# Token rows spread on chip, projection weights in three parts, a second load queue and new engine orders in a vision-transformer layer

## The chip, the cores and the metric

The kernel runs on the 8 cores of one Trainium2 chip. Each core takes 8 of the 64 images and works alone, with no exchange between cores. The metric is the device time in microseconds of the slowest core, so lower is better.

## The reference, cut to what matters

```python
# tokens: 36 patches of 768 numbers an image, plus one class token, width 256
z = _layernorm(patches, ln1_g, ln1_b)
z = einsum('bnp,pe->bne', z, W_proj) + b_proj
z = _layernorm(z, ln2_g, ln2_b)
h = concatenate([cls, z], axis=1) + pos_emb          # 37 tokens an image
# causal attention with a distance penalty, 16 heads of 16
x = _layernorm(h); Q, K, V = x @ Wq.T + bq, x @ Wk.T + bk, x @ Wv.T + bv
attn = softmax(Q K^T / 4 masked, minus |i - j|)
h = h + (attn @ V) @ Wo.T + bo
# feed-forward: rows and weights quantised to int8, multiplied, scaled back
h = h + int8_matmul(_layernorm(h), ffn_rhs)
```

## The kernel before, in words

A core's 296 token rows are cut into three tiles of 2, 3 and 3 images (74, 111 and 111 rows), and for attention into four blocks of two images. All five engines run orders written out by hand: each instruction waits on semaphores and stays where it is written, so an engine whose next instruction waits does nothing that stands behind it. The names below are the functions of the kernel; the number in brackets is the tile or the block.

**The stages of a tile.** `moments(1, t)` and `variance(1, t)` on DVE take mean and variance of the raw patches (`xr`). `log_variance` and `root_guess` on ACT make a first guess at the root, and a few one-column steps on DVE refine it (`patch_root`, `patch_error`, `patch_deviation`, which ends in `musig`). `proj(t, part)` on PE multiplies the transposed patches `xg` (patches `xc` times the gain, by DVE for tile 0 and by POOL for tiles 1 and 2) with the projection weights `wraw`. `norm_rows(t)` transposes `musig` on PE, `musig_evac(t)` copies it out on ACT, and `centre(t)` adds the mean's part to the projection. Then `moments(2, t)`, `gain2`, `newton_error(2, t)`, `newton(2, t)` and `tokens(t)` give the token rows `h`, and `moments(3, t)` to `norm3(t)` the normalised rows `hn`. Moments number 4 belong to the feed-forward.

**Attention.** `ht(t)` transposes `hn`; `k`, `q` (by tile) and `v` (by block) are products on PE that ACT copies out (`k_evac` in four instructions, `q_evac` in two, `v_evac` in two). `score(b)` needs q and k of its images; DVE takes `row_max(b)` and `shifted(b)`, ACT `exponentials(b)`; `pt(b)` transposes the probabilities, `pv(b)` multiplies with v, DVE divides (`totals`, `attn_norm`), `ot(b)` transposes back, `wo(t)` is the output product.

**The end.** `output_sums` on ACT sums the output weights; POOL makes centred weights of them (`centred_weights`), then the quantised feed-forward weights (`ffn_quotients`), then the residual rows (`residual_rows`, `hb`), which `deviation(t)` on DVE needs. Quantising, `qt`, `ff` and `finish` end the kernel, and each tile is stored.

**Loads.** All loads are issued by SP in one queue, in this order: constants (93 KB), xr 0, xc 0, two halves of the projection weights, the bias row, xr 1, xc 1, the token rows (448 KB: four 256-wide rows repeated for 112 partitions), xc 2, xr 2, attention weights, feed-forward weights. `WARM_UP` is a count of matmuls on a tile of ones ahead of the first projection.

## Time and profile before

| what | value |
|---|---|
| device time, median of 3 runs | 68.45 us (67.79 to 69.36) |
| profiled execution, slowest core (core 2) | span 66.1 us |
| spans of the eight cores | 62.2 to 66.1 us |
| PE / DVE / ACT / POOL busy share | 75% / 53% / 43% / 40% |
| HBM read | 4.50 MB |

A span runs from a core's first to its last instruction. The device time holds a little more: the median stands 68.45 - 66.1 = 2.35 us above the span of the profiled execution's slowest core, and this is taken as what lies around a span. The times of two executions of this kernel differ by up to 1.6 us. In the timeline one line is a run of like instructions, given with the start of the first and the time to the end of the last; a float32 matmul shows as two records of PE.

### The profile page before, as it was taken

What the parts mean: (1) busy time and instruction counts of PE and PEld (TensorE: products, weight loads), DVE (VectorE), ACT (ScalarE), POOL (GpSimd) and SP (SyncE); (2) the same over time, 40 slices, a digit from 0 to 9 for tenths busy, and PEclk for the clock granted to TensorE, in tenths of its full rate; (3) what the DMA queues carried; (4) which work ended last, traced back from release to release, by engine and by line L of the source; (5) the groups of instructions that cost most, each with busy time, mean ns of one, the idle gap of its engine ahead of it and who ended that gap; (6) DMA issues with size and microseconds to landing.
All of it is one profiled execution on the core that took longest, in us unless ns stands there. A gap on an engine that the chain in (4) does not pass through costs nothing.

```text
span 66.1 us, 1791 instructions; the slowest of 8 cores (62.2 to 66.1 us)
## 1 busy us (share of the span) xinstructions
PE 49.3 (75%) x536; PEld 36.9 (56%) x536; DVE 35.0 (53%) x123; ACT 28.6 (43%) x89; POOL 26.6 (40%) x54
## 2 busy tenths in 40 slices
PE   1995006998699987878969997999997999646000
PEld 1994005642446455366939976989896776423000
DVE  0050075371275699678759045174744278888340
ACT  3400003000515026668993699556459813774000
POOL 4979500006691000199000000004998886366300
PEclk9999955559955999999999999999999999999955
DMA  0597999999980000000000000000000000000113
GB/s 0 123 153 153 337 281 267 225 267 226 335 319 35 5 0 0 0 15 0 0 0 0 0 10 0 0 0 10 0 15 0 5 0 0 0 0 0 50 38 101
DMA packets 2138, 4.91 MB, mean 74 GB/s; under 512 B 257, under 2 KB 818, under 8 KB 2130
## 3 DMA queue, kind: packets, MB, share of 16 engines
q1 hardware_dynamic: 2130, 4.81, 28.2%
q8 instruction: 4, 0.07, 0.5%
q14 instruction: 4, 0.03, 0.2%
HBM read 4.50 MB, written 0.31 MB: 73 GB/s over the span
## 4 chain that ended last, share of the span: by engine, by line
PE 44%; issue 13%; DMA 12%; ACT 8%; DVE 8%; POOL 5%; SPq 2%; DVEq 2%; POOLq 1%; ACTq 0%
PE ps L587 17%; DMA wraw<-w_proj 12%; PE ps L635 6%; PE ps L693 5%; PE ps L646 3%; PE ps L714 3%; PE ps L605 3%; POOL err L312 2%; ACT KK L394 2%; PE ps L623 2%; PE ps L597 2%; PE ps L666 1%; ACT guess L368 1%; DVE hn L882 1%; PE ps L678 1%
## 5 line engine op out<-in xcount | busy, mean ns | idle before, releaser
L587 PE MATMUL ps<-wraw,xg 128*111 128x256 f32 (+1 forms) x36 | 12.8, 509 | 4.6 <-DMA wraw<-w_proj 4.6
L587 PEld LDWEIGHTS ps<-wraw,xg 128*111 128x111 f32 (+1 forms) x36 | 7.5, 225 | 8.6 <-issue 6.5
L363 ACT ACTIVATE logv<-mv,epsc 111x1 f32<-111x1 f32 (+1 forms) x9 | 2.5, 291 | 9.4 <-DVE mv L800 9.3
L270 POOL TENSOR_SCALAR frnd<-ft,fscale 128x256 f32<-128x256 f32 x2 | 1.0, 483 | 13.9 <-DVE fscale L991 13.9
L635 PE MATMUL ps<-hT,wa 128*128 128x111 f32 (+1 forms) x48 | 6.0, 276 | 0.7 <-ACT hT L385 0.7
L635 PEld LDWEIGHTS ps<-hT,wa 128*128 128x128 f32 x48 | 5.6, 191 | 1.0 <-issue 0.8
L279 POOL TENSOR_TENSOR xg<-xc,consts_sb 128x666 f32<-128x666 f32 x2 | 2.6, 1300 | 7.4 <-DMA xc<-x_cols 7.4
L739 PE MATMUL ps<-ones 128*128 128x128 f32 x24 | 4.5, 368 | 1.4 <-POOL ones L317 1.4
L739 PEld LDWEIGHTS ps<-ones 128*128 128x128 f32 x24 | 4.3, 281 | 1.4 <-issue 1.4
L646 PE MATMUL ps<-wa,hT 128*64 128x128 f32 x64 | 4.5, 281 | 0.5 <-ACT KK L394 0.5
L892 DVE TENSOR_REDUCE mx<-ps 101x16 f32<-101x592 f32 x4 | 3.1, 775 | 3.3 <-PE ps L666 3.2
L693 PE MATMUL ps<-V,pT 128*64 128x34 f32 (+1 forms) x128 | 4.6, 213 | 0.0
L693 PEld LDWEIGHTS ps<-V,pT 128*64 128x64 f32 (+1 forms) x128 | 4.5, 126 | 0.1
L394 ACT ACTIVATE KK<-ps,bkm,consts_sb 128x111 f32<-128x111 f32 (+1 forms) x12 | 4.2, 439 | 0.5 <-PE ps L635 0.5
L646 PEld LDWEIGHTS ps<-wa,hT 128*64 128x64 f32 x64 | 3.6, 136 | 0.9 <-issue 0.6
L786 DVE BATCH_NORM_STATS2 st<-xr 111x6 f32<-111x384 f32 (+1 forms) x6 | 3.0, 549 | 1.6 <-DMA xr<-x_rows 1.6
L378 ACT ACTIVATE musig_t<-ps 2x111 f32<-2x111 f32 (+1 forms) x3 | 0.7, 247 | 7.1 <-PE ps L597 7.1
L678 PE MATMUL ps<-consts_sb,probs 101*128 101x101 f32 x32 | 3.6, 255 | 0.1
L714 PE MATMUL ps<-woc,oT 128*111 128x257 f32 (+1 forms) x12 | 3.3, 395 | 0.4 <-ACT oT L447 0.4
L902 DVE TENSOR_TENSOR probs<-ps,mx 101x592 f32<-101x592 f32 x4 | 3.1, 774 | 0.7 <-DVE mx L892 0.5
L412 ACT ACTIVATE probs<-probs 101x592 f32<-101x592 f32 x4 | 2.9, 714 | 1.3 <-DVE probs L902 1.3
L286 POOL TENSOR_SCALAR wmean<-wsum 128x2 f32<-128x2 f32 x1 | 0.2, 235 | 7.7 <-ACT summed L466 7.7
(111 smaller groups left out, 102.0 us busy)
## 6 DMA issues: line engine op xcount, KB each, us to landing
wraw<-w_proj SPq DMA_DIRECT2D x2, 384.0 KB, 8.4
wa<-w_attn SPq DMA_DIRECT2D x1, 768.0 KB, 13.8
xr<-x_rows SPq DMA_DIRECT2D x2, 336.0 KB, 11.3
xc<-x_cols SPq DMA_DIRECT2D x2, 333.0 KB, 11.3
tokr<-token_rows SPq DMA_DIRECT2D x1, 448.0 KB, 12.1
wa<-w_attn SPq DMA_DIRECT2D x1, 256.0 KB, 13.7
ft<-ffn_t SPq DMA_DIRECT2D x1, 256.0 KB, 13.9
xr<-x_rows SPq DMA_DIRECT2D x1, 240.0 KB, 4.1
```

Source lines behind the costliest of these rows:

```text
L394: act.activation(KK[:, c, imgs(t), e, :], ps[:, bank_of["k", t, 0], c * ROWS[t]:(c + 1) * ROWS[t]] .rearrange("p (i n) -> p i n", n=TOKENS ...
L412: act.activation(e, e, ACT.Exp, scale=EXP_SCALE).then_inc(s_exp, 1)
L587: mm = pe.matmul(ps[0:PROJ_COLS[t], bank_of["proj", t, 0], 0:D], xg[t][:, k, :], wraw[:, k, :], start=(k == 0), stop=(t == 0 and k == KC - 1))
L635: mm = pe.matmul(ps[:, k_bank, c * ROWS[t]:(c + 1) * ROWS[t]], wa[:, which, k, c * P:(c + 1) * P], hT[:, k, imgs(t), 0:TOKENS], start=(k = ...
L646: mm = pe.matmul(ps[SLOT * e:SLOT * (e + 1), k_bank, a * P:(a + 1) * P], hT[:, k, 2 * b + a, :], wa[:, 2, k, e * P:(e + 1) * P], start=(k ...
L678: mm = pe.transpose(ps[:, k_bank, s * P:s * P + SPAN], probs[0:SPAN, b % 2, head:head + 2, :].rearrange("p e n -> p (e n)"), ident[0:SPAN, ...
L693: mm = pe.matmul(ps[rows, OUT_BANK, pair * PAIR:(pair + 1) * PAIR], pT[:, b % 2, c, s, rows], V[:, 2 * b + a, pair, :, :].rearrange("p e d ...
L714: mm = pe.matmul(ps[0:ROWS[t], k_bank, 0:D + 1], oT[:, c, imgs(t), :].rearrange("p i n -> p (i n)"), woc[:, c, :], start=(c == 0), stop=(c ...
L739: pe.matmul(ps[:, SCORE + 3, 0:P], ones[:], ones[:], start=True, stop=True)
L786: stats_at[n, t] = mark(dve.bn_stats(st1[0:r, t, k, :], xr[t][0:r, k * (PATCH_DIM // 2):(k + 1) * (PATCH_DIM // 2)]))
L892: max_at[b] = mark(dve.tensor_reduce(top, S, AX.X, ALU.max))
L902: dve.tensor_tensor(probs[0:SPAN, b % 2, :, 0:TOKENS].rearrange("p (s m) n -> p s m n", s=GROUPS), S, top.unsqueeze(3).to_broadcast([SPAN, ...
```

## The change

1. The 448 KB of `token_rows` go. In their place come one row of 3 x 256 numbers (`row_vecs`: bias, gain, output bias) and 39 rows of 368 numbers (`pos_rows`, 56 KB). Two matmuls spread them over the 112 rows (`spread_rows`: 512 columns from one row of ones; `position_rows`: 256 columns), and two copies on ACT bring them to `spread` and `pos`. POOL's addition that made `pos` goes.
2. The constants become `small` (128 x 21) and `tables` (128 x 165). These two, `row_vecs` and `pos_rows` are loaded by ACT's queue. SP's queue starts with xr 0, xc 0, then three parts of the projection weights, then xr and xc of tiles 1 and 2, then the attention weights in three loads (q and k, v, output).
3. A projection runs in three parts of four float32 records each in place of two of six, and the gained patches `xg` are made in three instructions a tile.
4. Behind the 12 warm-up matmuls and the two spreading matmuls stand 8 more (`WARM_ON`).
5. PE, DVE and ACT run in new orders: on PE `ht(0)` stands ahead of the last part of tile 2's projection, and behind it each tile's k, q and score follow one another; `output_sums` on ACT moves from ahead of `ht_evac(0)` to behind `q_evac(2)`.

```diff
+WARM_UP, WARM_ON = 12, 8
+VEC_BANK, POS_BANK = 3, 2
...
-    PE_ORDER = ([("proj", 0), ("proj", 1), ("proj", 2), ("ht", 0), ("k", 0), ("v", 0), ("ht", 1), ("q", 0), ("k", 1)]
+    PE_ORDER = ([("proj", 0), ("proj", 1), ("proj", 2), ("ht", 0), ("k", 0), ("q", 0), ("score", 0), ("v", 0)]
...
-            sp.dma_start(consts_sb[:], consts).then_inc(s_const, 16)
+            def load_attention(first, last):
+                return sp.dma_start(wa[:, first:last].rearrange("p w k d -> p (w k d)"),
+                                    w_attn[:, first * DC * D:last * DC * D])
+
             load_rows(0)
             load_columns(0)
-            for part in range(2):
-                half = KC // 2
-                sp.dma_start(wraw[:, half * part:half * (part + 1), :].rearrange("p k d -> p (k d)"),
-                             w_proj[:, half * part * D:half * (part + 1) * D]).then_inc(s_wproj[part], 16)
-            sp.dma_start(rowv[:], row_vecs).then_inc(s_rowv, 16)
-            load_rows(1)
-            load_columns(1)
-            sp.dma_start(tokr[:].rearrange("p a d -> p (a d)"), token_rows).then_inc(s_tokr, 16)
-            load_columns(2)
-            load_rows(2)
-            sp.dma_start(wa[:, 0:3].rearrange("p w k d -> p (w k d)"), w_attn[:, 0:3 * DC * D]).then_inc(s_wqkv, 16)
-            sp.dma_start(wa[:, 3].rearrange("p k d -> p (k d)"), w_attn[:, 3 * DC * D:]).then_inc(s_wo, 16)
+            for part in range(PARTS):
+                sp.dma_start(wraw[:, CHUNKS * part:CHUNKS * (part + 1), :].rearrange("p k d -> p (k d)"),
+                             w_proj[:, CHUNKS * part * D:CHUNKS * (part + 1) * D]).then_inc(s_wproj[part], 16)
+            for t in range(1, TILES):
+                load_rows(t)
+                load_columns(t)
+            load_attention(0, 2).then_inc(s_wqk, 16)
+            load_attention(2, 3).then_inc(s_wv, 16)
+            load_attention(3, 4).then_inc(s_wo, 16)
...
-                pool.tensor_tensor(xg[t][:], xc[t][:], sm[:, G1:G1 + KC].unsqueeze(2).to_broadcast([P, KC, ROWS[t]]),
-                                   ALU.mult).then_inc(s_xg[t], 1)
+                for part in range(PARTS):
+                    ks = slice(CHUNKS * part, CHUNKS * (part + 1))
+                    pool.tensor_tensor(xg[t][:, ks, :], xc[t][:, ks, :],
+                                       sm[:, G1:G1 + KC][:, ks].unsqueeze(2).to_broadcast([P, CHUNKS, ROWS[t]]),
+                                       ALU.mult).then_inc(s_xg[t], 1)
...
+            act.dma_start(sm[:], small).then_inc(s_small, 16)
+            act.dma_start(rowv[:].rearrange("p a d -> p (a d)"), row_vecs).then_inc(s_rowv, 16)
+            act.dma_start(posr[:], pos_rows).then_inc(s_posr, 16)
+            act.dma_start(tables_sb[:], tables).then_inc(s_tables, 16)
...
+            def spread_evac():
+
+                act.wait_ge(s_spread_mm, 1)
+                act.activation(spread[:].rearrange("p a d -> p (a d)"), ps[0:MAXR, VEC_BANK, :],
+                               ACT.Copy).then_inc(s_spread, 1)
+
+            def pos_evac():
+                act.wait_ge(s_pos_mm, 1)
+                act.activation(pos[:], ps[0:MAXR, POS_BANK, 0:D], ACT.Copy).then_inc(s_pos, 1)
...
+            spread_evac()
+            pos_evac()
             log_variance(1, 0)
             root_guess(1, 0)
             musig_evac(0)
             sc_evac()
+            log_variance(2, 0)
+            root_guess(2, 0)
             log_variance(1, 1)
             root_guess(1, 1)
-            log_variance(2, 0)
-            musig_evac(1)
-            root_guess(2, 0)
+            log_variance(3, 0)
+            root_guess(3, 0)
             log_variance(1, 2)
             root_guess(1, 2)
+            musig_evac(1)
...
+            def spread_rows():
+
+                pe.wait_ge(s_rowv, 16)
+                pe.matmul(ps[0:MAXR, VEC_BANK, :], ones[0:1, 0:MAXR], rowv[:, G2:BO + 1, :].rearrange("p a d -> p (a d)"),
+                          start=True, stop=True).then_inc(s_spread_mm, 1)
+
+            def position_rows():
+
+                pe.wait_ge(s_posr, 16)
+                pe.matmul(ps[0:MAXR, POS_BANK, 0:D], posr[:, 0:MAXR], posr[:, MAXR:], start=True,
+                          stop=True).then_inc(s_pos_mm, 1)
+
+            def warm(count):
+                for _ in range(count):
+                    pe.matmul(ps[:, SCORE, 0:P], ones[:], ones[:], start=True, stop=True)
...
-            for _ in range(WARM_UP):
-                pe.matmul(ps[:, SCORE + 3, 0:P], ones[:], ones[:], start=True, stop=True)
+            warm(WARM_UP)
+            spread_rows()
+            position_rows()
+            warm(WARM_ON)
             proj(0, 0)
             proj(0, 1)
             norm_rows(0)
+            proj(0, 2)
             centre(0)
+            pe.wait_ge(s_spread, 1)
             proj(1, 0)
+            proj(1, 1)
             norm_rows(1)
-            proj(1, 1)
+            proj(1, 2)
             centre(1)
             proj(2, 0)
+            proj(2, 1)
             norm_rows(2)
-            proj(2, 1)
+            ht(0)
+            proj(2, 2)
...
-            scaled_patches()
             moments(1, 0)
             variance(1, 0)
+            scaled_patches()
             patch_mean(0)
             patch_root(0)
             patch_error(0)
             patch_deviation(0)
+            moments(2, 0)
+            variance(2, 0)
+            halves(2, 0)
+            gain2(0)
+            newton_error(2, 0)
+            newton(2, 0)
             moments(1, 1)
```

Three places of the orders follow, each before and then after. The first is DVE behind tile 0's `patch_deviation`; rows with 111 belong to tile 1, rows with 74 to tile 0, and `BN_STATS st<-xr` are `moments(1, t)`, `st<-ps` `moments(2, t)`, `st<-h` `moments(3, t)`.

```order
L786 BN_STATS st<-xr 111x6 x2
L800 BN_AGGR mv<-st 111x2
L830 TENSOR_SCALAR musig<-mv 111x1
L831 TENSOR_SCALAR eps<-mv 111x1
L832 TENSOR_SCALAR var<-mv 111x1
L839 TENSOR_SCALAR sig<-guess,var,consts_sb 111x1
L794 BN_STATS st<-ps 74x6
L845 TENSOR_SCALAR err<-sig,guess 111x1
L800 BN_AGGR mv<-st 74x2
L851 TENSOR_SCALAR musig<-err,sig 111x1
```

```order
L848 BN_STATS st<-ps 74x6
L854 BN_AGGR mv<-st 74x2
L861 TENSOR_SCALAR minus_half<-mv,eps 74x1
L923 SCALAR_TENSOR_TENSOR hg<-ps,mv,spread 74x256
L870 TENSOR_SCALAR err<-guess,minus_half 74x1
L876 TENSOR_SCALAR rstd<-err,guess 74x1
L840 BN_STATS st<-xr 111x6 x2
L932 SCALAR_TENSOR_TENSOR h<-hg,rstd,pos 74x256
L854 BN_AGGR mv<-st 111x2
L848 BN_STATS st<-h 74x6
L884 TENSOR_SCALAR musig<-mv 111x1
L885 TENSOR_SCALAR eps<-mv 111x1
```

Tile 1's patch statistics (`BN_STATS st<-xr 111x6`) stood first and now stand behind tile 0's second normalisation, up to its `rstd`; its `musig` comes another 12 rows behind them, behind tile 0's third statistics.

The second is ACT, from `log_variance` of tile 1's patches (before) and from the same instruction (after) on; `musig_t<-ps 2x111` is `musig_evac(1)`, the last `logv<-mv,epsc 111x1` ahead of it (after) is tile 2's.

```order
L363 ACTIVATE logv<-mv,epsc 111x1
L368 ACTIVATE guess<-logv 111x1
L363 ACTIVATE logv<-mv,eps 74x1
L378 ACTIVATE musig_t<-ps 2x111
L368 ACTIVATE guess<-logv 74x1
L363 ACTIVATE logv<-mv,epsc 111x1
L368 ACTIVATE guess<-logv 111x1
```

```order
L378 ACTIVATE logv<-mv,epsc 111x1
L383 ACTIVATE guess<-logv 111x1
L378 ACTIVATE logv<-mv,epsc 74x1
L383 ACTIVATE guess<-logv 74x1
L378 ACTIVATE logv<-mv,epsc 111x1
L383 ACTIVATE guess<-logv 111x1
L403 ACTIVATE musig_t<-ps 2x111
```

`musig_evac(1)` stood ahead of tile 2's log and guess and now stands behind them.

The third is PE from the end of the projections on; `L635` (now `L680`) are the q and k products in matmuls of 74 or 111 columns, `L646` (now `L693`) v, `L659` and `L666` (now `L706` and `L713`) the score.

```order
L623 MATMUL ps<-consts_sb,hn 128x74 x2
L635 MATMUL ps<-hT,wa 128x74 x4
L646 MATMUL ps<-wa,hT 64x128 x8
L623 MATMUL ps<-consts_sb,hn 128x111 x2
L635 MATMUL ps<-hT,wa 128x74 x4
L635 MATMUL ps<-hT,wa 128x111 x4
L659 MATMUL ps<-decayb,rep 101x148 x4
L666 MATMUL ps<-KK,Q 37x74 x16
L623 MATMUL ps<-consts_sb,hn 128x111 x2
L635 MATMUL ps<-hT,wa 128x111 x12
```

```order
L650 MATMUL ps<-sc,musig_t 111x256
L680 MATMUL ps<-hT,wa 128x74 x8
L706 MATMUL ps<-decayb,rep 101x148 x4
L713 MATMUL ps<-KK,Q 37x74 x16
L693 MATMUL ps<-wa,hT 64x128 x8
L668 MATMUL ps<-tables_sb,hn 128x111 x2
L680 MATMUL ps<-hT,wa 128x111 x8
L706 MATMUL ps<-decayb,rep 101x148 x4
L713 MATMUL ps<-KK,Q 37x74 x16
```

Before, v of block 0, `ht(1)` and k of tile 1 stood between k of tile 0 and the first score; now nothing but q of tile 0 does, and the same pattern comes back for tiles 1 and 2.

## Rows read from the trace of the kernel before

**Rows 1.** Spans and mean granted clock of two cores.

```profile
...
core 2: 66.1 us, clock 0.897
core 3: 62.2 us, clock 0.966
...
```

**Rows 2.** The page's slices, granted TensorE clock, core 2.

```profile
...
PEclk9999955559955999999999999999999999999955
...
```

**Rows 3.** Core 2, busy time by stretch: engines, clock, DMA share, GB/s.

```profile
2.50:5.00 2.50, 2.50 (x15) 2.50 (x15) 0.95 (x4) 0.00 (x0) 2.14 (x4) 1.00 1.00 154
```

**Rows 4.** Timeline of core 2 up to tile 0: start, us, engine, line.

```profile
4.81 1.06 PE L739 MATMUL ps<-ones 128*128 128x128 f32 x8
...
10.44 4.55 PE L587 MATMUL ps<-wraw,xg 128*98 128x256 f32 x10 [4.58 <-DMA wraw<-w_proj]
...
14.72 1.30 POOL L279 TENSOR_TENSOR xg<-xc,consts_sb 128x666 f32<-128x666 f32 x1 [7.25 <-DMA xc<-x_cols]
...
17.07 0.62 PE L605 MATMUL ps<-sc,musig_t 2*74 2x256 f32 x2 [0.73 <-ACT sc L374]
...
19.10 1.02 DVE L786 BATCH_NORM_STATS2 st<-xr 111x6 f32<-111x384 f32 x2 [0.34 <-DMA xr<-x_rows]
```

**Rows 5.** The same timeline of core 3.

```profile
1.41 5.46 PE L739 MATMUL ps<-ones 128*128 128x128 f32 x24 [1.41 <-POOL ones L317]
...
8.72 2.49 PE L587 MATMUL ps<-wraw,xg 128*98 128x256 f32 x10 [1.85 <-DMA wraw<-w_proj]
...
13.28 0.62 PE L605 MATMUL ps<-sc,musig_t 2*74 2x256 f32 x2 [0.73 <-ACT sc L374]
```

**Rows 6.** Core 2, busy time in the three stretches behind tile 0's centring.

```profile
17.69:27.59 9.90, 9.37 (x34) 5.34 (x34) 7.55 (x33) 3.66 (x16) 2.17 (x6) 0.83 0.21 76
27.59:49.56 21.97, 19.77 (x383) 17.52 (x383) 12.81 (x33) 15.21 (x44) 7.47 (x13) 1.00 0.02 4
49.56:66.10 16.54, 9.18 (x82) 6.37 (x80) 9.33 (x34) 6.94 (x24) 8.71 (x20) 0.90 0.07 19
```

**Rows 7.** Timeline of core 2: steps of a normalisation chain.

```profile
10.65 0.30 ACT L363 ACTIVATE logv<-mv,epsc 74x1 f32<-74x1 f32 x1 [8.31 <-DVE mv L800]
...
11.42 0.27 DVE L839 TENSOR_SCALAR sig<-guess,var,consts_sb 74x1 f32<-74x1 f32 x1 [0.49 <-ACT guess L368]
...
12.11 0.21 DVE L851 TENSOR_SCALAR musig<-err,sig 74x1 f32<-74x1 f32 x1
...
17.91 0.42 DVE L794 BATCH_NORM_STATS2 st<-ps 74x6 f32<-74x256 f32 x1
```

**Rows 8.** Timeline of core 2: evacuations of k, v and q.

```profile
29.75 1.33 ACT L394 ACTIVATE KK<-ps,bkm,consts_sb 128x74 f32<-128x74 f32 x4 [0.46 <-PE ps L635]
...
31.64 0.79 ACT L405 ACTIVATE V<-ps 64x256 f32<-64x256 f32 x2
...
32.77 0.54 ACT L433 ACTIVATE Q<-ps,consts_sb 128x74 f32<-128x74 f32 x2
...
33.35 1.45 ACT L394 ACTIVATE KK<-ps,bkm,consts_sb 128x111 f32<-128x111 f32 x4
...
33.66 0.43 PE L659 MATMUL ps<-decayb,rep 37*101 37x148 bf16 x4 [0.41 <-ACT Q L433]
```

**Rows 9.** The page's group of the exponentials, mean in ns.

```profile
L412 ACT ACTIVATE probs<-probs 101x592 f32<-101x592 f32 x4 | 2.9, 714 | 1.3 <-DVE probs L902 1.3
```

**Rows 10.** Timeline of core 2: POOL ahead of the first deviation.

```profile
27.82 0.23 POOL L286 TENSOR_SCALAR wmean<-wsum 128x2 f32<-128x2 f32 x1 [7.74 <-ACT summed L466]
...
30.42 1.04 POOL L294 TENSOR_SCALAR ob<-tokr,bmean 112x256 f32<-112x256 f32 x1
...
45.32 0.48 POOL L270 TENSOR_SCALAR frnd<-ft,fscale 128x256 f32<-128x256 f32 x1 [13.86 <-DVE fscale L991]
...
50.74 0.72 POOL L303 TENSOR_TENSOR hb<-hb,ob 74x256 f32<-74x256 f32 x1
...
52.42 0.42 DVE L935 TENSOR_TENSOR dev<-ps,hb 74x256 f32<-74x256 f32 x1 [1.87 <-PE ps L714]
```

More of the change, by code:

```diff
@@ L47 @@
 N_MASKS = TOKENS
+PARTS = 3
+CHUNKS = KC // PARTS
+POS_ROWS = TOKENS + 2
+BP, G2, BO = 0, 1, 2
 SC = 96
@@ L89, in build_program @@
     rep = sb("rep", [P, SPAN], BF16)
-    rowv = sb("rowv", [1, D])
-    tokr = sb("tokr", [MAXR, 4, D])
+    rowv = sb("rowv", [1, 3, D])
+    posr = sb("posr", [POS_ROWS, MAXR + D])
+    spread = sb("spread", [MAXR, 2, D])
     pos = sb("pos", [MAXR, D])
@@ L154, in build_program @@
     res = sb("res", [P, TILES, D])
-    s_rowv, s_const, s_tokr = sem("s_rowv"), sem("s_const"), sem("s_tokr")
-    s_wproj = [sem("s_wproj0"), sem("s_wproj1")]
-    s_wqkv, s_wo, s_ffn = sem("s_wqkv"), sem("s_wo_load"), sem("s_ffn")
+    s_rowv, s_small, s_tables, s_posr = sem("s_rowv"), sem("s_small"), sem("s_tables"), sem("s_posr")
+    s_wproj = [sem(f"s_wproj{part}") for part in range(PARTS)]
+    s_wqk, s_wv, s_wo, s_ffn = sem("s_wqk"), sem("s_wv_load"), sem("s_wo_load"), sem("s_ffn")
     s_xc = [sem(f"s_xc{t}") for t in range(TILES)]
@@ L293, in centred_weights @@
                                        ALU.add).then_inc(s_woc, 1)
-                step(pool.tensor_scalar(ob[:], tokr[:, 3, :], bmean[:, 0:1], None, ALU.add))
+                pool.wait_ge(s_spread, 1)
+                step(pool.tensor_scalar(ob[:], spread[:, 1, :], bmean[:, 0:1], None, ALU.add))
             def residual_rows(t):
@@ L464, in output_sums @@
                     act.wait_ge(s_wsum, c + 1)
[L465 to L466 removed]
+                act.wait_ge(s_spread, 1)
+                act.activation(summed[0:MAXR, :], spread[:, 1, :], ACT.Copy, accum_out=bsum[:]).then_inc(s_wsum, 1)
+            spread_evac()
+            pos_evac()
             log_variance(1, 0)
@@ L575, in proj @@
                     bank("proj", t, 0)
-                    pe.wait_ge(s_xg[t], 1)
                     if t == 0:
                         pe.wait_ge(s_proj_rows, 3)
+                pe.wait_ge(s_xg[t], part + 1)
                 if t == 0:
                     pe.wait_ge(s_wproj[part], 16)
-                for k in range(part * KC // 2, (part + 1) * KC // 2):
+                for k in range(part * CHUNKS, (part + 1) * CHUNKS):
                     if t == 0 and k == KC - 1:
@@ L584, in proj @@
                         pe.wait_ge(s_sel, 1)
-                        pe.matmul(ps[SC:SC + 2, bank_of["proj", 0, 0], 0:D], sel[:], rowv[:, 0:D], start=False,
+                        pe.matmul(ps[SC:SC + 2, bank_of["proj", 0, 0], 0:D], sel[:], rowv[:, BP, :], start=False,
                                   stop=False, skip_group_check=True)
@@ L753, in _ @@
             for kind, i in PE_ORDER:
-                if kind == "proj":
+                if kind == "proj" or (kind, i) == ("ht", 0):
                     continue
@@ L856, in scaled_patches @@
                 dve.wait_ge(s_xc[0], 16)
-                dve.tensor_tensor(xg[0][:, :, 0:ROWS[0]], xc[0][:],
-                                  sm[:, G1:G1 + KC].unsqueeze(2).to_broadcast([P, KC, ROWS[0]]),
-                                  ALU.mult).then_inc(s_xg[0], 1)
+                for part in range(PARTS):
+                    ks = slice(CHUNKS * part, CHUNKS * (part + 1))
+                    dve.tensor_tensor(xg[0][:, ks, 0:ROWS[0]], xc[0][:, ks, :],
+                                      sm[:, G1:G1 + KC][:, ks].unsqueeze(2).to_broadcast([P, CHUNKS, ROWS[0]]),
+                                      ALU.mult).then_inc(s_xg[0], 1)
             def gain2(t):
```

123 lines of the change are left out of this document (59 added, 64 removed), and 5 rows, old and new, of the table PE_ORDER.

## Prediction

> **What bounds the kernel now.** I read the list of cores first, then the timelines, last the busy time by stretch. The slowest core spans 66.1 us and the fastest 62.2 [rows 1], and the timelines show where the 3.9 us lie. In core 2 `centre(0)`, the last step of tile 0's projection, ends at 17.07 + 0.62 = 17.69 [rows 4]; in core 3 it ends at 13.90 [rows 5]. From there to the end core 2 takes 66.1 - 17.69 = 48.4 us and core 3 takes 62.2 - 13.9 = 48.3. So the kernel is a start that differs by core, up to a mark I call C (17.69 or 13.90), and a fixed chain of 48.4 us behind it, set by the orders of the engines.
>
> The start is made by loads and clock. In core 2 the first projection begins at 10.44, when the weights land; its ten records take 4.55 us where core 3 needs 2.49 from 8.72 on [rows 4, 5]. The granted clock is half (1.2 GHz) in those slices of core 2 [rows 2], after an idle PE from 4.81 + 1.06 = 5.87 to 10.44. Core 3 idled 1.85 us, from 6.87 to 8.72, and its records ran at the full rate.
>
> The chain behind C has three stretches [rows 6]: 9.90 us to the end of `centre(2)`, 21.97 to the first `ot`, 16.54 to the end. In the middle one PE is busy 19.77 of 21.97, so PE idles 2.2 there: it is bound by PE's work, and whatever makes PE wait is added nearly whole.
>
> **The start after the change.** Loads: ahead of the first weights stood 93 + 240 + 222 KB; the first half, 384 KB, landed at 10.44 less a hop. Now 240 + 222 KB and a third of 256 KB stand on SP's queue and 152 KB on ACT's, 870 KB in place of 939, and one issue of 0.4 us ahead of them is gone. Core 2's weights would come some 0.7 us sooner, at 9.7; the second and third parts come while the first is multiplied. The 56 + 3 KB in place of 448 KB help only what lands later (xr 2, xc 2), and I give that nothing: xr 2 was there at 19.10 at the latest [rows 4], and the new order asks for it later than that (below).
>
> Here a rule and a row meet. In core 2 the DMA engines are 1.00 busy from 2.5 to 5.0 us while they move 154 GB/s [rows 3], so there is no idle engine for a second queue to use. The Trainium skill, DMA: Bandwidth & Descriptors, under "Issuing engines are not separate DMA queues", says that loads started by several engines share the same 16 DMA engines and that only issue time is saved. By that rule the four small loads delay the large ones as if they stood in the same queue, and the time is the 9.7 above; if they ran beside them for free it would be some half a microsecond less, which the warm-up below covers.
>
> PE: the 12 old warm-ups end at 5.87 in core 2 and at 1.41 + 5.46 = 6.87 in core 3. Behind them now come `spread_rows` (four times the columns of a warm-up of two records; at 1.06 / 8 = 0.13 or a little less a record, about 0.95 us), `position_rows` (0.47) and 8 warm-ups (16 records, 1.9): 3.3 us. So PE is free at 9.2 to 10.2, later than the first weights on a core like 3, and busy up to there, which holds the clock at full. From the first record to C core 3 took 13.90 - 8.72 = 5.2; `norm_rows(0)` now lies inside the projection, which saves 0.3. C comes at 9.2 + 4.9 = 14.1 to 10.2 + 4.9 = 15.1; I take **C = 14.6**. The slowest core gains 3.1 us there, a core like 3 loses 0.7.
>
> **From C to the end of `centre(2)`.** Times from C. `moments(2, 0)` starts at 0.2 and lasts 0.42 [rows 7]; with the variance, log and guess (0.77 from log to the step of DVE that uses the guess [rows 7]) and two steps of refinement, `newton(2, 0)` is out at 2.1. Only now come `moments(1, 1)` (1.02 [rows 4], to 3.2), `tokens(0)` (as long as a 256-column `moments`, 0.4 to 0.5, to 3.7), `moments(3, 0)` and variance (to 4.4), and tile 0's third guess (0.1 + 0.77 + a step), behind which `patch_deviation(1)` stands: `musig` of tile 1 is out at 5.6. Before, its statistics ran while tile 0 was still projected. PE has done `proj(1, 0)` and `proj(1, 1)` by 1.9 (8 records of 0.23, from 2.49 less a tail over nine); POOL's part of `xg` is there (core 2 had xc 1 at 14.72 [rows 4], and a third of 1.30 is 0.43). PE waits 3.8 us for `norm_rows(1)`.
>
> Next `moments(1, 2)` (to 6.8), `norm3(0)` (7.2), variance (7.4), and on ACT log and guess of tile 2 ahead of `musig_evac(1)` (to 8.4). PE did `norm_rows(1)` and `proj(1, 2)` by 7.0 and waits again for `centre(1)`, 8.5 to 9.1. Then eight records (1.9), `norm_rows(2)` and `ht(0)` (0.3 each), four records (0.95), `centre(2)` (0.6): 13.1. The stretch was 9.9: **+3.2**. That hn of tile 0 is ready at 7.2 (before 9.1) buys nothing, since `ht(0)` stands at 11.3.
>
> **From there to the first `ot`.** Times from the end of `centre(2)`. PE's work is 19.77 less `ht(0)`: 19.4. What has changed is what PE does while ACT copies k and q out. Five waits [rows 8, 9]:
> - `score(0)`: k is done at 1.0, q at 2.05; ACT copies k from 1.2 (1.33), then q (0.54) to 3.05, and the score starts 0.35 behind it (32.77 + 0.54 to 33.66): 1.35 idle.
> - `k(1)`: `v(0)` ends at 5.1; ACT takes v (0.79), then `ht_evac(1)` (about 0.4, an estimate from half of v's), to 6.4; k starts at 6.6, `ht(1)` had ended at 5.4: 1.2 idle.
> - `score(1)`: q of tile 1 done at 8.6; ACT has k (1.45), `exponentials(0)` (0.71) and q (0.6) in a row from 7.8: to 10.5, score at 10.75: 2.15 idle.
> - `k(2)` behind v_evac(1) and ht_evac(2): 0.8 idle.
> - `score(2)` behind k and q of tile 2, 2.05 of copies from 0.15 after k: 1.5 idle.
>
> Sum 7.0, so 19.4 + 7.0 = 26.4 in place of 21.97: **+4.4**. Before, v of another block and k or q of another tile filled each of these waits.
>
> **The end.** `output_sums` (four ACT steps and their reads, about 1.8 with the sum row) now ends 20.4 into that stretch, 6.0 ahead of the first `ot`. POOL then needs 30.42 + 1.04 - 27.82 = 3.64 for the centred weights and 50.74 + 0.72 - 45.32 = 6.14 for the feed-forward weights and tile 0's residual rows [rows 10]: 10.0 with hops, so `hb` of tile 0 comes 4.0 behind the first `ot`. `deviation(0)` came 52.42 - 49.56 = 2.86 behind it. It now waits 1.1, and `totals(3)`, `attn_norm(3)` and with them `ot(3)` and the last `wo` are queued behind it on DVE: **+1.1**. Bounds: 0 if DVE's later steps absorb it, 1.3.
>
> **The clock.** A PE that idles 3.8 us behind 1.9 us of work is near core 2's 4.57 us of idle, which was followed by half clock, and above core 3's 1.85, which was not. At half clock `proj(1, 2)` is hidden in the wait for `centre(1)`, but the eight records behind it cost 1.9 more. I take 0.6; the ends are 0 and 3 (a second drop in the waits of the attention).
>
> **Sum.** 14.6 + 13.1 + 26.4 + 17.6 + 0.6 = 72.3 us of span for the slowest core. With the 2.35 by which the median stands above the profiled span: **74.6 us**, against 68.45. Copies out of PSUM for `spread` and `pos` (ACT, at about 7 to 8 us, when it has no work), the three-part `xg` and the ACT queue's issues cost nothing: the warm-ups cover them; without that cover they would cost about 1 us at C.
>
> **The rivals.**
> - The chain behind C stays at 48.4 and only the start changes: 14.6 + 48.4 + 2.35 = 65.3, faster. For it: two of the three causes in the slowest core's start go (load, clock), and hn of tile 0 is earlier. Against: the waits above follow from rows and in-order engines. It holds if PE has `musig(1)` by C + 2. 0.07.
> - The first stretch is as I say and the attention costs nothing, because other gaps close: 65.3 + 3.2 = 68.5, no change. Against: PE idled only 2.2 in the whole stretch, so there is nothing to close. 0.06.
> - The clock falls twice or stays half through the first scores: +3 in place of +0.6, 77.0. Speaking for it: PE waits in eight places. 0.15.
> - The forecast, 71 to 76: 0.72.
>
> **How the numbers follow.** Slower takes the forecast and the third rival, 0.87; within 2% (which is also about what a measurement of this kernel can tell from no change) is 0.06; faster 0.07. The range runs from 71.0 (C at 14.1, no clock loss, no POOL wait, and a quarter of the waits smaller than worked out) to 77.2 (C at 15.1, the second clock drop).
>
> **What would show it.** In the changed profile: C between 14 and 15 on all cores, at full clock up to it; PE waiting 3 to 4 us at `norm_rows(1)` with DVE's `musig` as the releaser, and again for `musig_t` of tile 1; waits of 1 to 2 us at the first three scores, released by the copy of q; `deviation(0)` waiting for POOL's `hb`. From C to the end should stand 56 to 58 us. It is wrong if `musig(1)` is ready soon after C, if the copies of k and q run at another pace, or if the loads land so much sooner that C falls far below 14, which the 20 warm-ups forbid.

## The result: 82.96 us, against a forecast of 74.6

The changed kernel takes 82.96 us (median of 5 runs, 82.06 to 84.08), against 68.45 before (67.79 to 69.36). The ratio of the fast executions alone (82.06 and 82.82 of these five) to those of before is 1.2105, with a 95% interval from 1.1912 to 1.2297; medians below are over all executions. It is slower, as forecast, but by 14.5 us instead of 6.2, and outside the range.

The profiled execution took 82.06 us. The list of cores, which answers [rows 1], gives span and mean granted clock:

```profile
...
core 2: 75.4 us, clock 0.845
...
core 7: 80.3 us, clock 0.766
...
```

Seven cores span 75.4 to 77.4 us, and one 80.3. Over the 40 core spans of the five runs the median is 77.0, a quarter is over 80.9 and the longest is 82.3. So there is a typical core, and in every run at least one of the eight is some 3 to 5 us worse.

The page's slices of the granted clock (2.0 us each) of core 7, which answer [rows 2]:

```profile
...
PEclk9999999996555579995555555555569999999965
...
```

and of core 2 (1.9 us each):

```profile
...
PEclk9999999857965559999999659998579999998555
...
```

Core 7 holds the full rate (2.4 GHz) up to 18 us, is at half rate or near it in the slices from 18 to 30 and again from 36 to 60. Core 2 holds it up to 13, loses it from there to 19 and from 21 to 28, and then for some 4 to 6 us at a time, around 43 and 53. The slices up to the first projection are at full rate in both, which before they were not in core 2.

The three stretches behind C in core 7, which answer [rows 6]; in the same order as there: length, then busy time of PE, its weight load, DVE, ACT and POOL, then clock, DMA share and GB/s:

```profile
14.72:30.51 15.79, 11.78 (x36) 6.62 (x35) 10.08 (x41) 3.79 (x15) 2.45 (x8) 0.68 0.16 54
30.51:64.26 33.75, 28.64 (x382) 25.37 (x382) 12.42 (x31) 16.66 (x47) 7.36 (x14) 0.65 0.01 2
64.26:80.30 16.04, 9.11 (x80) 6.29 (x80) 9.34 (x34) 6.55 (x23) 8.66 (x20) 0.89 0.07 21
```

They were 9.90, 21.97 and 16.54. The first two lengthened by 5.9 and 11.8 us at a clock of 0.68 and 0.65; the third is 0.5 shorter.

The timeline of PE in core 7 (start, length, engine, line, and in brackets the idle time before it with its releaser), which answers [rows 4, 5]:

```profile
7.76 2.05 PE L633 MATMUL ps<-ones 128*128 128x128 f32 x16
9.65 1.89 PE L614 MATMUL ps<-wraw,xg 128*98 128x256 f32 x8
...
14.10 0.62 PE L650 MATMUL ps<-sc,musig_t 2*74 2x256 f32 x2 [0.62 <-ACT sc L399]
14.65 1.98 PE L614 MATMUL ps<-wraw,xg 128*111 128x256 f32 x8
20.63 0.53 PE L642 MATMUL ps<-tables_sb,musig 111*2 111x111 f32 x2 [4.00 <-DVE musig L905]
21.09 2.04 PE L614 MATMUL ps<-wraw,xg 128*111 128x256 f32 x4
23.15 1.16 PE L650 MATMUL ps<-sc,musig_t 2*111 2x256 f32 x2
24.23 3.75 PE L614 MATMUL ps<-wraw,xg 128*111 128x256 f32 x8
...
33.87 0.43 PE L706 MATMUL ps<-decayb,rep 37*101 37x148 bf16 x4 [1.42 <-ACT Q L458]
...
37.28 3.73 PE L680 MATMUL ps<-hT,wa 128*128 128x111 f32 x16 [0.97 <-ACT hT L410]
42.18 0.70 PE L706 MATMUL ps<-decayb,rep 37*101 37x148 bf16 x4 [1.17 <-ACT Q L458]
...
49.93 3.72 PE L680 MATMUL ps<-hT,wa 128*128 128x111 f32 x16 [0.60 <-ACT hT L410]
54.59 0.70 PE L706 MATMUL ps<-decayb,rep 37*101 37x148 bf16 x4 [0.94 <-ACT Q L458]
```

C is 14.10 + 0.62 = 14.72. The waits stand where the forecast put them: 4.00 us for `musig(1)`, then one at each of the first three scores (released by the copy of q) and at `k(1)` and `k(2)` (released by the copy of hT). What the forecast did not have is the length of the records between them: sixteen of `k(1)` take 3.73 us. Core 2 is at full rate in these places, and the same sixteen take 2.01:

```profile
33.25 0.43 PE L706 MATMUL ps<-decayb,rep 37*101 37x148 bf16 x4 [1.42 <-ACT Q L458]
...
36.66 2.01 PE L680 MATMUL ps<-hT,wa 128*128 128x111 f32 x16 [1.14 <-ACT hT L410]
40.65 0.43 PE L706 MATMUL ps<-decayb,rep 37*101 37x148 bf16 x4 [1.98 <-ACT Q L458]
...
46.88 2.01 PE L680 MATMUL ps<-hT,wa 128*128 128x111 f32 x16 [0.60 <-ACT hT L410]
50.28 0.43 PE L706 MATMUL ps<-decayb,rep 37*101 37x148 bf16 x4 [1.39 <-ACT Q L458]
```

### The profile page after: what moved, and what is told of

The parts are those of the page before. It is cut to its first block, busy times and chain, and to the rows that moved or that the text cites. A ratio compares the mean times of both kernels' runs of the same rounds, so it can differ in the third digit from the quotient of the medians.

```text
span 80.3 us, 1856 instructions; the slowest of 8 cores (75.4 to 80.3 us)
## 1 busy us (share of the span) xinstructions
PE 62.2 (77%) x556; PEld 47.3 (59%) x556; DVE 35.8 (45%) x125; ACT 30.3 (38%) x91; POOL 26.3 (33%) x57
## 4 chain that ended last, share of the span: by engine, by line
PE 66%; issue 11%; ACT 8%; DVE 5%; POOL 4%; DVEq 1%; POOLq 1%; ACTq 0%
PE ps L614 12%; PE ps L680 9%; PE ps L633 8%; PE ps L693 8%; PE ps L740 6%; PE ps L725 6%; PE ps L650 3%; ACT KK L419 3%; PE ps L706 3%; PE ps L713 3%; PE ps L761 3%; ACT Q L458 2%; POOL err L325 2%; PE ps L642 2%; PE ps L622 1%
## 5 line engine op out<-in xcount | busy, mean ns | idle before, releaser
L680 PE MATMUL ps<-hT,wa 128*128 128x111 f32 (+1 forms) x48 | 9.5, 377 | 1.6 <-ACT hT L410 1.6
L680 PEld LDWEIGHTS ps<-hT,wa 128*128 128x128 f32 x48 | 8.8, 284 | 2.5 <-issue 2.5
L633 PE MATMUL ps<-ones 128*128 128x128 f32 x40 | 6.7, 341 | 1.4 <-POOL ones L330 1.4
L633 PEld LDWEIGHTS ps<-ones 128*128 128x128 f32 x40 | 6.4, 252 | 1.7 <-issue 1.7
L693 PE MATMUL ps<-wa,hT 128*64 128x128 f32 x64 | 6.3, 356 | 0.0
L419 ACT ACTIVATE KK<-ps,bkm,sm 128x111 f32<-128x111 f32 (+1 forms) x12 | 4.2, 434 | 4.9 <-PE ps L680 4.9
L693 PEld LDWEIGHTS ps<-wa,hT 128*64 128x64 f32 x64 | 5.1, 179 | 0.7 <-issue 0.5
L290 POOL TENSOR_TENSOR xg<-xc,sm 128x222 f32<-128x222 f32 x6 | 3.2, 556 | 5.8 <-DMA xc<-x_cols 5.8
L706 PE MATMUL ps<-decayb,rep 37*101 37x148 bf16 x16 | 2.3, 278 | 3.5 <-ACT Q L458 3.5
L725 PE MATMUL ps<-tables_sb,probs 101*128 101x101 f32 x32 | 5.0, 318 | 0.0
L430 ACT ACTIVATE V<-ps 64x256 f32<-64x256 f32 x8 | 3.1, 386 | 4.4 <-PE ps L693 4.3
L725 PEld LDWEIGHTS ps<-tables_sb,probs 101*128 101x128 f32 x32 | 4.1, 181 | 0.5 <-issue 0.4
```

Source lines behind the costliest of these rows:

```text
L290: pool.tensor_tensor(xg[t][:, ks, :], xc[t][:, ks, :], sm[:, G1:G1 + KC][:, ks].unsqueeze(2).to_broadcast([P, CHUNKS, ROWS[t]]), ALU.mult) ...
L419: act.activation(KK[:, c, imgs(t), e, :], ps[:, bank_of["k", t, 0], c * ROWS[t]:(c + 1) * ROWS[t]] .rearrange("p (i n) -> p i n", n=TOKENS ...
L430: act.activation(V[rows, 2 * b:2 * b + 2, :, e, 0:HD], ps[rows, bank_of["v", b, 0], 0:D].rearrange("p (i a d) -> p i a d", i=2, d=HD), ACT ...
L633: pe.matmul(ps[:, SCORE, 0:P], ones[:], ones[:], start=True, stop=True)
L680: mm = pe.matmul(ps[:, k_bank, c * ROWS[t]:(c + 1) * ROWS[t]], wa[:, which, k, c * P:(c + 1) * P], hT[:, k, imgs(t), 0:TOKENS], start=(k = ...
L693: mm = pe.matmul(ps[SLOT * e:SLOT * (e + 1), k_bank, a * P:(a + 1) * P], hT[:, k, 2 * b + a, :], wa[:, 2, k, e * P:(e + 1) * P], start=(k ...
```

## The experiments

Two theories. **Waits:** the extra over 74.6 is TensorE at half rate, brought about by the new waits, in both stages; then matmuls of `ones` that nobody reads, put into the waits, should bring the forecast's times without its clock term, though the waits stay as long. **Orders:** the chain itself is longer than worked out (more waits, slower copies, later loads); then such matmuls add work and bring nothing. Rivals inside the first are that one stage alone makes the loss, or that the new load path does. Times are medians of device time; "cores" are the spans of all cores in all runs of that kernel. The kernel before ran on the same chip in each group: 68.49 us beside `filled_all`, `proj_old`, `attn_old` and `loads_only`, 68.53 beside `filled_proj`, `filled_attn`, `late_spread` and `late_filled`, and 69.24 beside the other four. The changed kernel was not run again beside them.

**All waits filled** (`filled_all`). On the changed kernel:

```diff
-    IDLE = {("qt", 0): 1}
+    IDLE = {("qt", 0): 1, ("k", 1): 3, ("score", 1): 7, ("k", 2): 2, ("score", 2): 5}
...
+            def fill(count, k_bank):
+                for _ in range(count):
+                    pe.matmul(ps[:, k_bank, 0:P], ones[:], ones[:], start=True, stop=True)
...
+                if b == 0:
+                    fill(4, OUT_BANK)
                 bank("score", b, 0)
...
             proj(1, 1)
+            fill(14, SCORE)
             norm_rows(1)
             proj(1, 2)
+            fill(4, SCORE)
             centre(1)
```

> The changed kernel with matmuls on the tile of ones added where PE waited: 14 ahead of norm_rows(1), 4 ahead of centre(1), 4 ahead of score(0), 3 ahead of k(1), 7 ahead of score(1), 2 ahead of k(2), 5 ahead of score(2). They write banks that nobody reads. Clock theory (the waits are as predicted, 57.1 us behind C, and the rest of the loss is half clock after them): full clock from the first projection to the last ot, no core over 73 us, time 74.2, within 73 to 76. Rival (the excess is slower copies or slower PE work for another reason): the fillers only add work, time 83 or more. Half way (only part of the windows refill): 77 to 79.

Measured: 78.20 us (76.43 to 78.75, 5 runs), 4.8 less than the changed kernel for 39 matmuls more (lowest against lowest 5.6). But the clock theory gave 74.2, within 73 to 76, and no core over 73, and that was missed: cores from 72.3, median 74.2, to 77.1. The profiled execution took 76.43. In it seven cores span 72.4 to 73.2 us and are at full rate up to the last slices; the eighth, core 7, spans 74.7 and loses the clock ahead of its first projection, behind a wait for a small load (last section). Slices of core 2:

```profile
...
PEclk9999999999999999999999999999999999999855
...
```

and its three stretches, cut at the same marks:

```profile
15.71:28.77 13.06, 11.96 (x71) 9.08 (x71) 10.08 (x41) 3.51 (x14) 2.34 (x8) 1.00 0.15 52
28.77:55.40 26.63, 24.53 (x422) 22.15 (x423) 12.51 (x31) 16.49 (x49) 5.16 (x11) 1.00 0.01 2
55.40:73.20 17.80, 9.30 (x82) 6.36 (x80) 9.38 (x34) 6.59 (x23) 10.80 (x23) 0.88 0.07 19
```

13.06, 26.63 and 17.80, where the forecast had 13.1, 26.4 and 17.6. At held clock the chain has the length that was worked out, so the orders theory falls, and in these cores the clock is what lay between. The other four executions, of 77.79 to 78.75 us, left no trace; their cores of 74 us and more have clocks of 0.91 to 0.95, so they still lose some, and where is not shown. The wait for POOL is in core 2's timeline too:

```profile
55.40 0.56 PE L757 MATMUL ps<-tables_sb,on 101*128 101x101 f32 x4
...
58.82 0.72 POOL L316 TENSOR_TENSOR hb<-hb,ob 74x256 f32<-74x256 f32 x1
...
59.64 0.42 DVE L999 TENSOR_TENSOR dev<-ps,hb 74x256 f32<-74x256 f32 x1 [3.25 <-POOL hb L316]
...
61.43 0.36 PE L757 MATMUL ps<-tables_sb,on 101*128 101x101 f32 x2 [1.36 <-DVE on L982]
```

**One stage filled.** `filled_proj` has the 14 and 4 of the projection alone, `filled_attn` the others alone, both shown against `filled_all`:

```diff
 filled_proj
-    IDLE = {("qt", 0): 1, ("k", 1): 3, ("score", 1): 7, ("k", 2): 2, ("score", 2): 5}
+    IDLE = {("qt", 0): 1}
-                if b == 0:
-                    fill(4, OUT_BANK)
 filled_attn
-            fill(14, SCORE)
-            fill(4, SCORE)
```

> The changed kernel with fillers in the projection stage only: 14 ahead of norm_rows(1), 4 ahead of centre(1). If the half clock of the attention is caused by the attention's own waits: the 2.5 us that the stage lost come back and no more, 80 to 81. If the first long wait is what starts the falls: 76 to 78, near filled_all.

> The changed kernel with fillers in the attention only (4, 3, 7, 2 and 5 ahead of score(0), k(1), score(1), k(2) and score(2)). If each stage loses the clock to its own waits: 2.5 us above filled_all, 79 to 81, with half clock in the slices behind the wait for norm_rows(1) and full clock from the first score on. If the first wait carries over: 82 or more.

Measured: `filled_proj` 81.06 (79.55 to 82.74, 6 runs), `filled_attn` 79.53 (78.67 to 80.38, 4 runs). Expected were 80 to 81 and 79 to 81, if each stage loses the clock to its own waits. Slices of `filled_proj`, core 1:

```profile
...
PEclk9999999999999999965555557999999999999555
...
```

and of `filled_attn`, core 1:

```profile
...
PEclk9999999999755555999999999999999999999755
...
```

Behind C each kernel loses the clock in the stage that was left with its waits, and holds it in the other; so do the other seven cores of each profile. Filling gives 1.9 and 3.4 us apart and 4.8 together: both stages take part. That the attention takes the larger part is not shown: the 1.5 us between the two medians is no more than their scatter, and the median cores are alike (76.0 in both).

**Half of the orders put back.** `proj_old` gives the changed kernel the old orders of the projection stage, `attn_old` those of the attention. Of the first this shows a piece of DVE's order (ACT's goes with it, and on PE `ht(0)` goes back behind `centre(2)`), of the second PE's (DVE's and ACT's go with it):

```diff
 proj_old
-            moments(2, 0)
-            variance(2, 0)
-            halves(2, 0)
-            gain2(0)
-            newton_error(2, 0)
-            newton(2, 0)
             moments(1, 1)
-            tokens(0)
             variance(1, 1)
-            moments(3, 0)
             patch_mean(1)
...
 attn_old
-    ... ("ht", 0), ("k", 0), ("q", 0), ("score", 0), ("v", 0)]
+    ... ("ht", 0), ("k", 0), ("v", 0), ("ht", 1), ("q", 0), ("k", 1)]
```

> The changed kernel with the projection stage in the orders of before (DVE up to norm3(0), ACT up to musig_evac(2), ht(0) behind centre(2)) and the new attention order. Waits alone: 14.7 + 9.9 + 26.4 + 17.6 + 2.35 = 71.0. With clock lost in the attention's waits 1 to 4 more: 72 to 75. If the attention alone loses the clock as the changed kernel's slowest core did, 77 or more, and then the projection stage is not what starts the falls.

> The changed kernel with the attention in the orders of before (PE behind centre(2), ACT behind musig_evac(2), DVE behind tokens(1)) and the new projection stage. With the projection stage as traced (15.8 on the slowest core) and the rest of before: 14.7 + 15.8 + 22 + 16.5 + 2.35 = 71.4; if the clock falls of the changed kernel's attention were carried over from the projection stage: 75 or more.

Measured: `proj_old` 76.81 (75.74 to 77.44, 5 runs; median core 73.8), `attn_old` 73.10 (72.77 to 77.57, 6 runs; median core 70.2). So against 82.96, undoing the attention's order brings 9.9 us and undoing the projection's 6.2; the forecast gave these two 4.4 (and 1.1 at the end) and 3.2. Both times lie between the alternatives that were expected (71.4 or 75 and more for `attn_old`; 72 to 75, or 77 and more, for `proj_old`), so these two alone do not decide. In `attn_old`, core 0, the clock is lost once:

```profile
...
PEclk9999999999985555579999999999999999999555
...
```

**The same two, filled.** `proj_old_filled` is `proj_old` with the attention's filler and three matmuls ahead of `k(0)`, `attn_old_filled` is `attn_old` with the 14 and 4:

```diff
 proj_old_filled
+    IDLE = {("qt", 0): 1, ("k", 0): 3, ("k", 1): 3, ("score", 1): 7, ("k", 2): 2, ("score", 2): 5}
...
+                if b == 0:
+                    fill(4, OUT_BANK)
                 bank("score", b, 0)
 attn_old_filled
             proj(1, 1)
+            fill(14, SCORE)
             norm_rows(1)
             proj(1, 2)
+            fill(4, SCORE)
             centre(1)
```

> proj_old with fillers in the new attention's waits (4, 3, 7, 2 and 5 ahead of score(0), k(1), score(1), k(2) and score(2)) and 3 ahead of k(0). The forecast's parts without clock: 14.7 + 9.9 + 26.4 + 17.6 = 68.6, and 1.7 around the span as the runs so far show: 70.3, up to 72.5 where a late small load delays a core. If the waits of the new attention order are not worth 4.4 + 1.1: under 67 or over 74.

> attn_old with fillers in the new projection stage (14 ahead of norm_rows(1), 4 ahead of centre(1)). Without clock loss: 14.7 + 13.1 + 22.0 + 16.5 = 66.3, and 1.7: 68.0, up to 70.5 with a late small load. The rival, that the projection stage's 3.2 us was mostly clock: 65.

Measured: `proj_old_filled` 73.24 (72.18 to 74.45, 4 runs), cores from 68.5, median 69.2; `attn_old_filled` 72.17 (70.70 to 73.38, 6 runs), cores from 65.9, median 68.8. Both are above the ranges expected (70.3 to 72.5, and 68.0 to 70.5). The shortest core of `loads_only` (next) spans 61.3. Shortest against shortest, the orders of the attention cost 68.5 - 61.3 = 7.2 and those of the projection 65.9 - 61.3 = 4.6, the fillers' own work in it; the forecast, tails in it, had 4.4 + 1.1 and 3.2. In the profile of `attn_old_filled` four cores lose the clock at the start of the attention, behind a wait of 1.47 us for `hn` of tile 1 that has no filler, while the other four pass the same wait at full rate; three lose it ahead of the first projection, behind the small load.

**The loads alone** (`loads_only`): the changed kernel's loads, spreading, weights in three parts and warm-ups, with the old orders on DVE, ACT and PE, of which one line of PE's is shown.

```diff
             norm_rows(2)
-            ht(0)
             proj(2, 2)
```

> The loads, the spreading, the three parts and the 8 further warm-ups of the change, with the DVE, ACT and attention orders of the kernel before (norm_rows behind the second part of each projection, ht(0) behind centre(2)). By the forecast's sum: C at 14.7, 48.4 behind it, 2.35 around: 65.4, so about 3 us faster than before (ratio 0.955). If the chain behind C is not fixed but ends on a load or on POOL: 67 to 69, ratio 0.98 to 1.01. If the second queue or the extra copies hurt: over 69.

Measured: 70.48 (64.98 to 72.03, 6 runs). One execution, the profiled one, took 64.98, where 65.4 was expected: all its cores span 61.3 to 63.3. Of the 48 core spans the median is 62.7, where the kernel before has 64.5 on the same chip, but five are over 67.1, at clocks of 0.82 to 0.84, where before had one of 56. A better typical core and a worse slowest one: the median run does not gain. Where those long cores lose the clock is not shown, as no execution with one was traced.

The profiled execution gives the chain behind C without clock loss. The three stretches of core 0, whose C is 14.99 + 0.62 = 15.61:

```profile
15.61:23.86 8.25, 7.77 (x34) 4.63 (x34) 7.37 (x33) 3.22 (x15) 2.14 (x8) 1.00 0.24 79
23.86:46.07 22.21, 19.78 (x383) 17.53 (x383) 13.14 (x33) 15.86 (x46) 7.36 (x13) 1.00 0.02 4
46.07:61.80 15.73, 9.13 (x82) 6.36 (x80) 9.38 (x34) 6.62 (x23) 8.29 (x20) 0.89 0.07 21
```

Against the 13.06, 26.63 and 17.80 of `filled_all` the new orders cost 4.8 us in the projection, 4.4 in the attention and 2.1 at the end, 11.3 together, before any clock is lost.

**Spreading later** (`late_spread`), to see whether the wait for a small load is what costs these cores their clock; then three matmuls ahead of `k(0)` (`late_filled`). The first is shown against `loads_only` (ACT's two copies move with it), the second against the first:

```diff
 late_spread
             warm(WARM_UP)
-            spread_rows()
-            position_rows()
             warm(WARM_ON)
             proj(0, 0)
             proj(0, 1)
+            spread_rows()
+            position_rows()
             norm_rows(0)
 late_filled
-    IDLE = {("qt", 0): 1}
+    IDLE = {("qt", 0): 1, ("k", 0): 3}
```

> loads_only with the two spreading matmuls and their copies moved behind the second part of tile 0's projection, so that PE no longer waits for the small loads ahead of its projection (all 20 warm-ups run in a row). If the cores of loads_only that took 67 to 70 us waited for a small load that landed late: no core over 65, time 64 to 66. If they lost the clock for another reason (waits behind C): the same spread of cores, 69 to 71.

> late_spread with 3 filler matmuls ahead of k(0), where PE waits 1.0 us for ht_evac(0). If the long cores come from a clock fall around that wait: fewer cores over 65 than late_spread, time 64 to 66. Otherwise no difference from late_spread within 1 us.

Measured: `late_spread` 72.43 (71.54 to 74.12, 4 runs), above even the 69 to 71 of its second theory, and with a median core of 66.5 where `loads_only` has 62.7. So a late load is not the only cause; why this order loses the clock in more cores is open. The timeline of PE in core 0 shows one place where it goes:

```profile
23.42 0.35 PE L667 MATMUL ps<-tables_sb,hn 74*128 74x74 f32 x2
24.78 1.08 PE L679 MATMUL ps<-hT,wa 128*128 128x74 f32 x8 [1.01 <-ACT hT L409]
25.80 1.66 PE L692 MATMUL ps<-wa,hT 128*64 128x128 f32 x16
27.39 0.63 PE L667 MATMUL ps<-tables_sb,hn 111*128 111x111 f32 x2
27.81 3.62 PE L679 MATMUL ps<-hT,wa 128*128 128x74 f32 x16
```

PE waits 1.01 us for the copy of hT, and within the next records the rate is half: sixteen of 74 columns take 3.62 where core 0 of `late_filled` needs 2.01, with the wait down to 0.30. Six of the eight cores of this profile are at half rate in the records behind this wait, two (1 and 6) pass it at full rate, and so do all eight of `loads_only`, which have the same 1.01 us. So the wait makes the fall possible and not certain. In `late_filled` all eight pass:

```profile
26.87 0.35 PE L667 MATMUL ps<-tables_sb,hn 74*128 74x74 f32 x2
27.05 0.88 PE L595 MATMUL ps<-ones 128*128 128x128 f32 x6
28.23 1.08 PE L679 MATMUL ps<-hT,wa 128*128 128x74 f32 x8 [0.30 <-ACT hT L409]
29.25 1.15 PE L692 MATMUL ps<-wa,hT 128*64 128x128 f32 x16
30.50 0.38 PE L667 MATMUL ps<-tables_sb,hn 111*128 111x111 f32 x2
30.85 2.01 PE L679 MATMUL ps<-hT,wa 128*128 128x74 f32 x16
```

`late_filled` takes 67.81 (66.70 to 68.29, 5 runs), short of the expected 64 to 66: three matmuls, which here last 0.88 us, bring 4.6 us. What is left of the loss in its profile lies in the projection, as in core 0, where the clock falls at `centre(0)` (15 to 22 us).

**The same three on the kernel before** (`before_k0`):

```diff
-    IDLE = {("qt", 0): 1}
+    IDLE = {("qt", 0): 1, ("k", 0): 3}
```

> The kernel before with 3 filler matmuls ahead of k(0), nothing else. Its long cores (66 to 67) are set by the start (loads and clock ahead of C), so no change: 67 to 68.5; only its rare core of 70 would go. If the same wait costs it as it cost loads_only: under 66.5.

Measured: 68.69 (68.11 to 70.14, 4 runs), as before. There the clock is lost ahead of C, in the wait for the weights [rows 2], and filler behind it changes nothing.

**The version that beats both** (`best1`): the loads of the change, the old orders, and filler in the short waits that are left. Shown against `loads_only` (ACT's copy `pos_evac` moves with `position_rows`):

```diff
-    IDLE = {("qt", 0): 1}
+    IDLE = {("qt", 0): 1, ("k", 0): 3, ("ht", 1): 1}
...
             spread_rows()
-            position_rows()
-            warm(WARM_ON)
+            warm(WARM_ON + 2)
             proj(0, 0)
             proj(0, 1)
+            position_rows()
             norm_rows(0)
             proj(0, 2)
+            fill(2, SCORE)
             centre(0)
...
             proj(2, 1)
+            fill(2, SCORE)
             norm_rows(2)
```

> loads_only with position_rows behind the second part of tile 0's projection and its two warm-ups' worth ahead of it, and fillers where the old order left PE short of work: 2 ahead of centre(0), 2 ahead of norm_rows(2), 3 ahead of k(0), 1 ahead of ht(1). If the long cores of loads_only and late_spread are clock falls that start in these short waits: no core over 65, time 64 to 66, under both kernels. If they start elsewhere: 67 to 70, as late_filled or loads_only.

Measured: **64.51 us** (64.37 to 64.73, 4 runs), against 69.24 (67.70 to 71.65) for the kernel before on the same chip: 6.8% less (lowest against lowest 4.9%), as expected with no core over 65, and every run under the fastest of before. All 32 core spans lie between 61.2 and 63.1, with the clock at 0.953 to 0.968. Slices of core 2, the slowest:

```profile
...
PEclk9999999999999999999999999999999999999555
...
```

Of the other kernels the runs scatter by 1.6 us and more, these lie within 0.4. The best execution of `loads_only`, 64.98, is near them: what `best1` gains is that every execution is like the best. It moves `position_rows`, adds fillers in four places and two warm-ups, all at once; which of these count was not tried.

## Why the prediction was wrong: the clock term

- **C** was forecast at 14.6, between 14.1 and 15.1; it is 14.72 in core 7, and 14.26 to 15.30 over the eight cores of this profile. Right, and at full clock up to the first projection. The warm-ups cover the loads: the first projection starts at 9.65, right behind them. In `filled_all`, whose start is the same, C lies at 14.80 to 15.71 in seven cores and at 17.17 in core 7, which waited for a small load; the forecast gave the loads on ACT's queue no such term.
- **The loads and the rule.** The forecast held that a second queue frees nothing, because in [rows 3] the DMA engines are 1.00 busy at 154 GB/s. In the same window core 7 now shows share and rate thus (last two columns):

```profile
2.50:5.00 2.50, 2.50 (x14) 2.50 (x14) 0.22 (x3) 1.28 (x1) 2.14 (x4) 1.00 1.06 245
```

  Core 2, whose row was read, went from 1.00 to 0.96 in share and from 154 to 220 in rate. Over the eight cores the share was 0.69 to 1.00 and is 0.82 to 1.06, while the rate was 105 to 168 GB/s and is 213 to 268. So the share in [rows 3] was no ceiling on bytes. As the Trainium skill has it (DMA: Bandwidth & Descriptors, "Issuing engines are not separate DMA queues"), the issuing engines share the DMA engines. A share that stays near 1 agrees with that; it does not follow that these move no more. What of the higher rate comes from the second queue and what from the other loads was not tried. It cost the forecast of C nothing, since the warm-ups hide it.
- **The base of the chain.** The forecast took 48.4 us behind C as fixed by the orders, because cores 2 and 3 of before agreed on it. They agreed by chance. In core 2 part of the first stretch was at half rate (clock 0.83 [rows 6]); core 3 was at full rate there, but its patch rows of tile 2 came late, and PE waited:

```profile
17.22 1.02 DVE L786 BATCH_NORM_STATS2 st<-xr 111x6 f32<-111x384 f32 x2 [2.25 <-DMA xr<-x_rows]
...
21.71 0.35 PE L597 MATMUL ps<-consts_sb,musig 111*2 111x111 f32 x2 [2.37 <-DVE musig L851]
```

  With the new loads and the old orders, `loads_only`, the chain of core 0 is 46.2 us and its first stretch 8.25, not 9.90. So giving nothing to the earlier `xr` was wrong for a core like 3, and that the 65.4 expected of `loads_only` was met by its best execution (64.98) is luck in part: C came later than the forecast's, the chain was shorter.
- **Stretch 1** (13.1): PE goes on with `musig(1)` at C + 5.9 (forecast 5.6), after a wait of 4.00 (3.8), and `centre(1)` ends at C + 9.6 (9.1), the order as worked out. It lasts 15.8 in core 7, since at half rate the eight records behind `centre(1)` take 3.75 instead of 1.9 and the rest is late by as much. With the clock held it is 13.06. The length was right, the price was not: over the 8.25 of `loads_only` the orders cost 4.8, not 3.2.
- **Stretch 2** (26.4): the five waits were forecast at 1.35, 1.2, 2.15, 0.8 and 1.5, together 7.0. In core 2 they are 1.42, 1.14, 1.98, 0.60 and 1.39: 6.5. The sum is right to half a microsecond, so the pace of the copies is that of [rows 8, 9]. The stretch lasts 33.75 in core 7; with the clock held, 26.6.
- **The end** (17.6): 16.0 in core 7. The wait of `deviation(0)` for `hb` came in `filled_all`, 4.24 us behind the first `ot` (forecast 4.0), where DVE stood 3.25 for POOL, as [rows 10] gave it, and PE 1.36 for `on` behind it. It came in six cores of the changed kernel as well, for 1.71 to 3.26 us, as in core 1:

```profile
63.37 0.42 DVE L991 TENSOR_TENSOR dev<-ps,hb 74x256 f32<-74x256 f32 x1 [3.26 <-POOL hb L316]
```

  Only in cores 0 and 7 is the second stretch so long that POOL is done in time. There one loss covered another.
- **The failed step** is "I take 0.6; the ends are 0 and 3". From C to the end the forecast less its clock term is 57.1, `filled_all` has 57.5 in core 2, while the changed kernel has 65.6 in core 7 (80.3 less 14.72) and 61.1 in core 2 (75.4 less 14.26). So the clock costs about 8 us in the slowest core and 4 in a typical one, where the forecast had 0.6. The step priced one fall, behind the wait of 3.8 us, and took it as ended after eight records. The runs show a second stage of falls: 24 us of slices at half rate in core 7's attention, behind waits of 0.6 to 1.4 us. The third rival named this (the clock stays half through the first scores) but had it at +3, and so did the range. (The range's own terms add up to 70.7 and 77.6, not 71.0 and 77.2; the measured time lies outside either way.)
- **Which core.** The places of the fall differ by core and by run, and the time is that of the slowest of eight. The forecast reasoned on one core. What one core in eight loses in most runs is paid in full, as `loads_only` shows without the new orders. Core 2 of the changed kernel, for one, is at half rate for the first eight records of tile 1 (3.43 us) behind the 0.62 us wait of `centre(0)`, which core 7 has as well and passes at full rate (1.98). Why the same instructions lose the clock in one core and keep it in the next is open.
- **Around the span** I added 2.35 us, a median less the span of another execution. Run by run the device time is 1.5 to 1.9 above the slowest core's span. That is 0.6 us in the other direction for the changed kernel.

The Trainium skill, TensorE: Matmul & The Clock Gate, "What's actually happening", advises for modelling that "the ramp penalty is <1% of a typical kernel span". That is said of the way up from the cold state. The loss here is of falls in the middle of the kernel, 4 us or 5% of a span of 77 and 8 us or 10% of one of 80, and for these the measurement decides. The same section says that the point of a change of clock varies from run to run; that agrees with the 40 core spans of one kernel, 75.4 to 82.3 us.
